# First tile selects by counting like the others; VectorE, TensorE, ScalarE and GpSimd take up a slot's work in another order

**Trace summary.** One profiled execution on the slowest core, in us unless ns is written; L12 is line 12 of the kernel. 1 busy time (PEld: TensorE's weight loads), 2 busy tenths in 40 slices (PEclk: granted clock), 3 DMA queues, 4 the chain that ended last, 5 costly groups with the idle time before them and its releaser, 6 DMA issues. The chain is left out here.

```text
span 4388.3 us, 72054 instructions
## 1 busy us (share of the span) xinstructions
PE 3341.1 (76%) x23376; PEld 2601.4 (59%) x23376; DVE 3318.2 (76%) x9003; ACT 2507.3 (57%) x5468; POOL 1515.3 (35%) x3759
## 2 busy tenths in 40 slices
PE   2378887778667888877767888778776788877787
PEld 1256665656555666655655666656554566656566
DVE  5977788895587887889378778888828877888861
ACT  1266667665256666676326666666623666676652
POOL 2254434431244443333114444433212544334310
PEclk8577777677767777776767777677776677776777
DMA  3000000000000000000000000000000000000000
GB/s 106 1 1 4 4 4 4 1 2 5 3 4 1 4 4 4 4 2 1 5 3 4 4 4 1 4 4 3 2 6 3 1 4 4 4 4 1 2 2 3
DMA packets 23915, 24.89 MB, mean 6 GB/s; under 512 B 6278, under 2 KB 22679, under 8 KB 23450
## 3 DMA queue, kind: packets, MB, share of 16 engines
q1 hardware_dynamic: 13198, 12.11, 1.0%
q10 hardware_dynamic: 10252, 7.38, 0.6%
HBM read 15.30 MB, written 4.19 MB: 4 GB/s over the span
## 5 line engine op out<-in xcount | busy, mean ns | idle before, releaser
L931 ACT ACTIVATE signs<-scores,limit 128x256 bf16<-128x256 f32 (+6 forms) x896 | 743.4, 830 | 249.4 <-POOL limit L1082 100.0
L1260 DVE MAX8 tops<-rest 128x8 f32<-128x256 f32 (+6 forms) x896 | 741.7, 828 | 31.4 <-DVE rest L1253 0.3
L939 ACT ACTIVATE probs<-ring 128x512 f32<-128x512 f32 (+3 forms) x768 | 373.6, 486 | 367.4 <-PE ring L690 337.2
L1082 POOL TENSOR_SCALAR limit<-sums,step_size,limit 128x1 f32<-128x1 f32 x448 | 191.6, 428 | 1093.7 <-ACT signs L931 1093.7
L689 PE MATMUL ring<-qT,kT 128*128 128x128 bf16 x2304 | 421.6, 263 | 165.5 <-issue 108.3
L810 PE MATMUL ring<-xgT,w 128*128 128x128 f32 x2048 | 435.9, 345 | 46.7 <-ACT o_part L888 44.1
L1209 DVE TENSOR_SCALAR_CACHE_REDUCE scores<-sring 128x512 f32<-128x512 f32 (+3 forms) x768 | 401.0, 544 | 41.0 <-PE sring L663 37.6
L690 PE MATMUL ring<-identb,drop 128*128 128x128 bf16 x2304 | 424.6, 264 | 0.0
L689 PEld LDWEIGHTS ring<-qT,kT 128*128 128x128 bf16 x2304 | 280.6, 122 | 238.0 <-issue 211.6
L931 ACT ACTIVATE signs<-scores,first_limit 128x256 bf16<-128x256 f32 (+6 forms) x448 | 371.1, 828 | 64.6 <-DVE scores L1209 14.5
L1253 DVE SCALAR_TENSOR_TENSOR rest<-scores,limit 128x256 f32<-128x256 f32 (+6 forms) x448 | 395.7, 883 | 10.3
(11 more groups left out here) (200 smaller groups left out, 7484.2 us busy)
## 6 DMA issues: line engine op xcount, KB each, us to landing
w<-in_W ACTq DMA_DIRECT2D x2, 2048.0 KB, 11.0
X<-in_x SPq DMA_DIRECT2D x32, 128.0 KB, 2.0
out<-X SPq DMA_DIRECT2D x32, 128.0 KB, 1.7
down_rows<-in_W_con ACTq DMA_DIRECT2D x1, 1024.0 KB, 5.9
up_rows<-in_W_expT SPq DMA_DIRECT2D x1, 1024.0 KB, 11.8
w_qkv<-in_WqkvT SPq DMA_DIRECT2D x1, 768.0 KB
down_tree<-in_down_tree ACTq DMA_DIRECT2D x1, 512.0 KB
up_tree<-in_up_tree SPq DMA_DIRECT2D x1, 512.0 KB
```

The lines of the kernel that those rows point to most:

```text
L931: nc.scalar.activation(signs[:, 0:width], scores[:, n % NS, 0:width], ACT.Sign, bias=at, scale=-1.0, accum_out=sums[:, n % NR, j:j + 1]).t ...
L939: nc.scalar.activation(probs[:, ex[0] % NP, 0:cw], ps[:, 0:cw], ACT.Exp, scale=1.0 / SCALE)\
L1260: nc.vector.max(tops[:, i:i + 8], left).then_inc(s["dve_step"], 1)
```

**Timings so far.**

| | before |
|---|---|
| time, median of 3 runs | 4387.65 us (4386.82 to 4396.51) |
| profiled execution | 4390.08 us, span 4388.3 us |
| TensorE matmul busy | 3341.1 us, 76% |
| VectorE busy | 3318.2 us, 76% |
| ScalarE busy | 2507.3 us, 57% |
| GpSimd busy | 1515.3 us, 35% |
| granted TensorE clock, mean | 0.716 of full speed |
| `rest<-scores,limit` (L1253), one at 128x256 and at 128x384 | 493 ns, 620 ns |
| flag to `far_rows` (L1225), `pick` (L1280), `thr` by MAX8 (L1282), one | 146 ns, 243 ns, 178 ns |
| `thr` of tile 0 (L1248), one | 153 ns |
| count on ScalarE (L931), 128x128 is not yet among its forms; one, 128x256 and 128x384 mixed, and the read of its sum | 512 ns, 189 ns |

**Reference program.**

```python
scores = (einsum('bihk,bjhk->bhij', qh_re, kt_re) + einsum('bihk,bjhk->bhij', qh_im, kt_im)) / math.sqrt(dh)
scores = scores * jnp.exp(log_decay)
scores = jnp.where(tril, scores, -jnp.inf)           # 1024 x 1024, 16 heads, 4 batches
attn = jax.nn.softmax(scores, axis=-1)
kk = max(1, math.ceil(0.0487 * N))                   # 50
vals, _ = jax.lax.top_k(attn, kk)
mask = (attn >= vals[..., -1:])
attn = attn * mask / (attn * mask).sum(-1)
out = einsum('bhij,bjhd->bihd', attn, v) @ Wo
# then: residual, LayerNorm, a butterfly feed-forward net, linear attention, top-1 of 8 experts
```

**Change tried.** Tile 0 is counted like the others: `counts_in` begins with head 0, the guess table has two more columns (a constant limit for rows under 50 keys, and each row's own middle rank), and `q == 4` and slot stage 5 also run for t = 0. `select` is split: `find_near` (cut off below the limit, 16 largest) stands first in the slot, ahead of flag and stages; the rest stays where it was. The copy of the scores moves to the end of VectorE's slot, and the score buffers go from five to four. TensorE makes the scores after the stages' middle part. ScalarE's norms move behind exps and counts, and GpSimd does a count's correction and `negate` (one slot later) ahead of the stages.

```diff
-NS = COPY_AHEAD + 1
+NS = COPY_AHEAD
...
-                    if head is not None and H <= head < HEADS]
+                    if head is not None and 0 <= head < HEADS]
...
-                        elif q == 4 and t > 0:
+                        elif q == 4:
...
-                        if own and 0 <= n + S_AHEAD < HEADS:
-                            score(n + S_AHEAD)
                         if own and 0 <= n - LAG < HEADS:
                             score_turned(n - LAG)
-                        if own and H <= n + 1 < HEADS:
+                        if own and 0 <= n + 1 < HEADS:
                             count_far(n + 1)
                         for r, t in stages_at(n, own, older):
                             middle(r, t)
                         for q, t in qstages_at(n, own):
                             q_middle(q, t)
+                        if own and 0 <= n + S_AHEAD < HEADS:
+                            score(n + S_AHEAD)
...
                         for head, j in (counts_in(n, 0) if own else []):
                             count(head, j)
-                        norms(n)
...
                         for head, j in (counts_in(n, 1) if own else []):
                             count(head, j)
+                        norms(n)
...
-                    def select(n):
+                    def find_near(n):
...
-                        if t == 0:
-                            dve.wait_ge(s["copied"], copied_upto(n))
-                            largest(n, link, ROUNDS)
-
-                            link(nc.vector.tensor_scalar(thr[:, 0:1], tops[:, TOPK - 1:TOPK], MASK / 2, None, ALU.max))
...
+                        dve.wait_ge(s["limit_set"], counted_upto(n, COUNTS - 1))
+                        link(nc.vector.scalar_tensor_tensor(left, sc, limit[:, r, 2:3], sc, ALU.is_gt, ALU.subtract, reverse1=True))
+                        for i in range(0, WINDOW, 8):
+                            link(nc.vector.max(tops[:, i:i + 8], left))
+                            if i + 8 < WINDOW:
+                                link(nc.vector.match_replace(out=left, in_to_replace=tops[:, i:i + 8], in_values=left, imm_value=TAKEN))
...
                     for n in slots(own, older):
-                        if own and H <= n < HEADS:
+                        if own and 0 <= n < HEADS:
+                            find_near(n)
+                        if own and 0 <= n < HEADS:
                             fetch_far(n)
-                        if own and 0 <= n + COPY_AHEAD < HEADS:
-                            copy_scores(n + COPY_AHEAD)
                         for r, t in stages_at(n, own, older):
                             stage(r, t)
...
+                        if own and 0 <= n + COPY_AHEAD < HEADS:
+                            copy_scores(n + COPY_AHEAD)
```

More of the change, by code:

```diff
@@ L94, in qstages_at @@
     q, t = QSLOTS.get(n % H), n // H + 1
-    return [(q, t)] if own and q is not None and 0 <= t < T and (q, t) != (QSTAGES - 1, 0) else []
+    return [(q, t)] if own and q is not None and 0 <= t < T else []
 def rope_tables():
@@ L139, in limit_tables @@
     slope = (np.exp(-(mid[:, None] / w[None, :]) ** 2 / 2) / math.sqrt(2 * math.pi) / w[None, :] * keys).sum(1)
-    return np.stack([mid * SCALE, -SCALE / (2 * slope)], 1).astype(np.float32)
+    short = np.arange(N) < TOPK
+    above_row = np.where(short, np.arange(N) + 1, AIM)
+    middle = (np.arange(N) // P + 1) * P / 2 - above_row
+    return np.stack([np.where(short, 0, mid * SCALE), np.where(short, 0, -SCALE / (2 * slope)), np.where(short, MASK / 2, 0),
+                     -middle], 1).astype(np.float32)
 BIAS = {"down": slice(0, D), "qkv1": slice(D, 4 * D), "o1": slice(4 * D, 5 * D), "gate": slice(5 * D, 5 * D + E_X)}
@@ L492, in batch_blocks @@
         tops = sb("tops", [P, 8 * ROUNDS])
-        pick = sb("pick", [P, WINDOW])
+        pick = sb("pick", [P, WINDOW + 1])
         thr = sb("thr", [P, 8])
@@ L921, in count @@
                             act.wait_ge(s["copied"], copied_upto(n))
-                            act.wait_ge(s["guess_ready"], n // H)
+                            act.wait_ge(s["guess_ready"], n // H + 1)
                             at = first_limit[:, n // H % 2, n % H:n % H + 1]
@@ L1046, in qstage @@
                         elif kk == 5:
-                            pool.wait_ge(s["form_ready"], t)
+                            pool.wait_ge(s["form_ready"], t + 1)
                             link(nc.gpsimd.tensor_tensor(spread[:, :], spread[:, :], k["root"][:, :], ALU.pow))
@@ L1051, in qstage @@
                                 nc.gpsimd.tensor_scalar(step[:, i, :], spread[:, :], k["guess"][:, t, 1:2], part, ALU.mult, ALU.mult)
-                            link(nc.gpsimd.tensor_scalar(first_limit[:, half, :], spread[:, :], k["guess"][:, t, 0:1], 1.0, ALU.mult, ALU.mult))
+                            link(nc.gpsimd.tensor_scalar(first_limit[:, half, :], spread[:, :], k["guess"][:, t, 0:1], k["guess"][:, t, 2:3], ALU.mult, ALU.add))
                             link(nc.gpsimd.tensor_scalar(spread[:, :], spread[:, :], 0.0, -MASK, ALU.is_equal, ALU.mult))
@@ L1084, in correct @@
                         else:
-                            link(nc.gpsimd.tensor_scalar(rank[:, r:r + 1], at, 0.5, -aim(t) / 2, ALU.mult, ALU.add))
+                            link(nc.gpsimd.tensor_scalar(rank[:, r:r + 1], at, k["root"][:, 0:1], k["guess"][:, t, 3:4], ALU.mult, ALU.add))
                             nc.gpsimd.tensor_scalar(far[:, r:r + 1], rank[:, r:r + 1], rank[:, r:r + 1], FAR, ALU.mult, ALU.is_gt)\
@@ L1118, in _ @@
                     for n in slots(own, older):
+                        for head, j in (counts_in(n, 0) if own else []):
+                            correct(head, j)
+                        if own and 0 < n + COPY_AHEAD <= HEADS and (n + COPY_AHEAD) % G == 0:
+                            negate(n + COPY_AHEAD - 1)
                         for r, t in stages_at(n, own, older):
@@ L1123, in _ @@
                                 qstage(q, t)
[L1124 to L1128, removed]
+                        for head, j in (counts_in(n, 1) if own else []):
+                            correct(head, j)
                         for r, t in stages_at(n, own, older):
@@ L1137, in _ @@
                     ditems, lns, steps, copies = [0], [0], [0], [0]
+                    if not older:
+                        nc.vector.memset(pick[:, WINDOW:WINDOW + 1], MASK / 2).then_inc(s["floor_set"], 1)
+                        dve.wait_ge(s["floor_set"], 1)
                     def dfull():
@@ L1237, in largest @@
                                                                imm_value=TAKEN))
+                    def find_near(n):
+                        t, r = n // H, n % NR
+                        width = (t + 1) * P
+                        sc, left = scores[:, n % NS, 0:width], rest[:, 0:width]
+                        dve.wait_ge(s["limit_set"], counted_upto(n, COUNTS - 1))
[4 more added lines that the diff above has]
+                                link(nc.vector.match_replace(out=left, in_to_replace=tops[:, i:i + 8], in_values=left, imm_value=TAKEN))
                     def select(n):
@@ L1242, in select @@
                         width = (t + 1) * P
-                        sc, left = scores[:, n % NS, 0:width], rest[:, 0:width]
-                        if t == 0:
-                            dve.wait_ge(s["copied"], copied_upto(n))
-                            largest(n, link, ROUNDS)
-                            link(nc.vector.tensor_scalar(thr[:, 0:1], tops[:, TOPK - 1:TOPK], MASK / 2, None, ALU.max))
[L1249 to L1256, removed]
-                            dve.wait_ge(s["dve_step"], steps[0])
[L1258 to L1282, removed]
@@ new lines, in select, with redo_link @@
+                        sc = scores[:, n % NS, 0:width]
+                        dve.wait_ge(s["drained"], far_item[0])
+                        off_by = dve.value_load(far_rows[0:1, r:r + 1].bitcast(mybir.dt.int32))
+                        with dve.If(off_by > 0):
+                            dve.sem_clear(s["redo_step"])
+                            dve.wait_ge(s["dve_step"], steps[0])
+                            redo = [0]
+                            def redo_link(ins):
+                                redo[0] += 1
+                                ins.then_inc(s["redo_step"], 1)
+                                dve.wait_ge(s["redo_step"], redo[0])
+                            largest(n, redo_link, ROUNDS)
+                            redo_link(nc.vector.tensor_copy(tops[:, 0:WINDOW], tops[:, TOPK - 1:TOPK].broadcast_to([P, WINDOW])))
+                            redo_link(nc.vector.memset(rank[:, r:r + 1], -float(N)))
@@ L1283, in select @@
+                        dve.wait_ge(s["dve_step"], steps[0])
+                        link(nc.vector.scalar_tensor_tensor(pick[:, 0:WINDOW], k["place"][:, :], rank[:, r:r + 1], tops[:, 0:WINDOW],
```

(6 more changed lines are left out.)

**After the run.** The edit cost 2.8% of the run time.

The changed kernel took 4515.59 us (median of 4 runs, 4510.09 to 4517.62), the kernel before 4392.08 us beside it; the ratio is 1.0276, with a 95% interval of 1.0258 to 1.0294. It is 2.8% slower. Its profiled execution has a span of 4515.9 us and a mean granted TensorE clock of 0.717 (before 0.716), so the mean clock does not explain the difference.

The account below looks back on a forecast made before the run. VectorE was taken to set the pace in tile 0, with TensorE the next limit, and both near their limit in later tiles. Sum: 4388 - 125 - 60 + 20, about 4220 us, range 4130 to 4330 us.

Parts of the forecast that it names:

- tile 0's counting: Tile 0's selection on VectorE: counting takes 2.5 us from each of 64 heads, 161 us; 110 to 140 reach the end.
- the near search in front: All tiles: VectorE has 1 to 4 us of work before asking for flag and stages' products; 60 us less waiting.
- new waits: Scores made and copied late: PSUM banks still tie TensorE to VectorE's copy, counts find scores only just copied; 20 us more.
- strongest way to the other side: Score, copy, count, correction chain without slack, 0.4 us more in 448 wider-tile heads, plus full searches: about 4410 us; slower 0.06.
- the two score banks: Two PSUM banks still tie TensorE to VectorE's copy (105.0 us), only at the other end of the slot.
- The waits for the experts: VectorE's 170.1 us waiting for experts' products: part goes, within the 60 us booked together with the flag's 145.6 us.
- the next limit: TensorE, busy some 78 of the 120 us in which tile 0 lies in one batch, limits the gain to 110 to 140 us.

**Why the prediction was wrong.**

The forecast was 4220 us and the kernel took 4516 us, where the kernel before took 4392 us. The forecast was a sum: 125 us less by tile 0's counting, 60 us less by the near search in front, 20 us more by new waits. Its direction failed. Its strongest way to the other side was a chain of score, copy, count and correction without slack, together with full searches after missed guesses, at about 4410 us. The late scores were part of what happened; the full searches did not happen, and the largest cost found, at the flag, the register load and the branch, was not in it.

- **The main cause is the new order, not tile 0's counting.** With the counting alone, in the old order, the kernel took 4363.96 us, 25 us faster than before. The new order on top of it costs 4516 - 4364 = 152 us.
- **The largest single part found is the place of the flag, the register load and the branch.** The near search (the cut and the 16 largest) was put first in the slot, and the check of the flag that calls a full search stayed with the rest of the selection, behind the stages. The forecast booked only the good side, that the flag's product would be there in time, and that side came true: VectorE's idle time before the flag's copy fell from 161.1 to 23.6 us. Two costs were put at nothing. One is the load and the branch. In the old order the load stood beneath the cut and the branch beneath the second maximum; in the new one the near search has ended before either begins. The idle time before `pick`, the first instruction behind the branch, is 233.0 us against 16.6 us, with a median of 0.58 us a head; 403 of the 512 heads show a gap there. The other is that the flag is copied later: TensorE's matmuls of the linear attention waited 141.6 us for that copy, against 66.0 us. With the flag's copy, the load and the branch put ahead of or beneath the second maximum, the kernel took 4406.02 us, 110 us less. The idle time before `pick` was then 36.9 us and TensorE's wait 80.9 us; how the 110 us divide between the two was not measured. The page "Perfetto Trace Analysis" of the Trainium skill says in its section "Sequencer Loop" that the sequencer pushes an engine's instructions into a queue and carries out control instructions itself. The trace agrees with that rule, in that load and branch leave 36.9 us of idle time for 512 heads when the second maximum is still running and 233.0 us when it has ended.
- **The late scores and the late copy cost 83 us, not the 20 us that were booked for all new waits.** The forecast held that the two score banks tie TensorE to VectorE's copy in any case, only at the other end of the slot. But made late, scores stand behind TensorE's long stages, and VectorE, which wants to copy them, waits: its idle time before the copies went from 41.0 to 169.2 us. With the scores and their copy put back ahead of the stages, and five score buffers, that idle time was 35.7 us and the kernel took 4432.66 us. TensorE's own wait for the copies went from 105.0 to 158.1 us by the change and stayed at 165.3 us in that kernel, so the late order alone does not explain it. It was 55.4 us with the counting alone, where no near search stands ahead of the copy.
- **The waits for the experts hardly shrank.** Part of 170.1 us was to go since VectorE has a few us of search in hand first; 162.8 us are left. Together with the flag's, 60 us were booked as gain. The flag's part came, 137 us of idle time, and more than that came back before `pick`.
- **The gain in tile 0 was mis-sized, 25 us for 110 to 140 us.** The instructions that fall away were counted well (161 us forecast; with the counting alone VectorE's busy time fell by 157 us). The step that failed is the next limit: TensorE's busy time, 78 of 120 us, was taken as the floor. That share is an average over slots that differ. In batches 1 to 3 tile 0 overlaps the older tiles' last stages, and in one stretch of 11 us TensorE is busy with their experts' matmuls for 10.86 us, at a granted clock of 0.50. In the kernel before, VectorE was at work for 9.79 of the 11 us in that stretch; now it waits there, 10.5 us at once. With VectorE busy for 50.92 us instead of 88.85, the 16 heads still take 98 of 99 us. Only in the first batch, which has no older tiles, did tile 0 get clearly shorter, from 90.8 to 67.4 us, and of that 7.5 us were lost again by a later start.

What stays open: the two costs of the order were taken back one at a time, 110 and 83 us. Their sum is more than the 152 us, so they overlap, or the rest of the new order has a gain of its own, or the flag's copy gains from a place that it had in neither order; a kernel with both taken back and the near search still in front was not run. ScalarE's late norms and GpSimd's earlier corrections were not tried alone. In the first of the two kernels the mean granted clock was 0.732 against 0.717, and its share in the 110 us is not known. Which engine holds the slots of tile 0 that have no experts' matmuls, and what the lower clock costs there, was not tested.

**What to carry to other kernels.**

In this kernel a register load and a branch left hardly any gap while an engine instruction issued ahead of them still ran, and a median gap of 0.58 us a head where the maxima had ended. Whoever splits a long selection should keep the check with the part that hides it, and read the idle time before the first instruction behind the branch. Where one engine's copy frees a buffer that another engine needs, work moved ahead of that copy makes the other engine wait (here 141.6 for 66.0 us); look at its waits before the move is booked as a gain. Before an engine's saved time is counted as gain, look for a stretch where the overlapping stages are missing (here the first batch): if the engine sets the pace only there, the saved time turns into waits elsewhere. The busy share of the next engine, averaged over many slots, is no floor either, when one run of its work fills 11 us on end.

**What the runs showed that was not expected.**

- With an engine 90% busy and hardly any waits (88.85 of 99 us, longest wait 0.6 us), 38 us of its work were taken away, and the stretch shortened by 1 us at most. Part of what held it, a run of matmuls that filled TensorE for 11 us, had been there before and had shown in none of VectorE's waits.
- Of the idle time taken from one place, about half or more came back at another: 96 of 196 us in the kernel with flag, load and branch put to the second maximum, 82 of 134 us in the one with scores and copy back ahead of the stages.
